# Loop over attention pairs written out, denominators' reciprocals moved to other steps, and work moved from GpSimd to VectorE

**Profile.** One profiled execution on the slowest core, in us unless ns is written; L12 is line 12 of the kernel. 1 busy time (PEld: TensorE's weight loads), 2 busy tenths in 40 slices (PEclk: granted clock), 3 DMA queues, 4 the chain that ended last, 5 costly groups with the idle time before them and its releaser, 6 DMA issues. The chain is left out here.

```text
span 4159.6 us, 54531 instructions
## 1 busy us (share of the span) xinstructions
PE 3902.9 (94%) x17552; PEld 2571.1 (62%) x17552; DVE 1749.0 (42%) x2511; ACT 1848.7 (44%) x1902; POOL 1875.6 (45%) x778
## 2 busy tenths in 40 slices
PE   6999999999987999899999899999999899988999
PEld 5889898898973444454444444444444444446887
DVE  5222213212114555455455455455455455543332
ACT  3212112121125666566566666566566566641111
POOL 1000000000004777688687777677777777770000
PEclk9999999999987999999999999999999999998999
DMA  5333423424347777777777777677677777725554
GB/s 200 129 120 121 146 105 133 145 91 146 106 119 170 161 165 168 162 159 168 160 160 167 153 165 163 147 164 164 150 163 163 155 165 164 158 72 194 192 190 156
DMA packets 522587, 632.09 MB, mean 152 GB/s; under 512 B 291772, under 2 KB 344380, under 8 KB 516600
## 3 DMA queue, kind: packets, MB, share of 16 engines
q1 hardware_dynamic: 500928, 603.39, 56.0%
q10 hardware_dynamic: 21432, 25.81, 2.3%
HBM read 362.48 MB, written 277.59 MB: 154 GB/s over the span
## 5 line engine op out<-in xcount | busy, mean ns | idle before, releaser
L706 POOL TENSOR_TENSOR prob_sum<-prob_sum,prob 128x1024 f32<-128x1024 f32 x576 | 1360.3, 2385 | 381.2 <-ACT prob L800 381.1
L854 DVE TENSOR_REDUCE half_max<-aux 128x1 f32<-128x512 f32 x1504 | 1014.1, 688 | 756.2 <-PE aux L985 753.0
L800 ACT ACTIVATE prob<-ps_s 128x1024 f32<-128x1024 f32 x768 | 776.4, 1025 | 815.1 <-PE ps_s L1023 786.7
L1037 PE MATMUL ps_o<-prob,v 128*64 128x512 f32 x3072 | 761.2, 614 | 17.4 <-issue 17.4
L985 PE MATMUL aux<-shared 128*128 128x512 f32 x1504 | 656.9, 450 | 117.8 <-DVE half_max L854 75.6
L671 POOL MEMSET offs<- 128x128 f32 x1 | 0.2, 205 | 1197.8 <-POOLq L67 1197.8
L985 PEld LDWEIGHTS aux<-shared 128*128 128x128 f32 x1504 | 284.8, 194 | 360.7 <-DVE half_max L854 211.7
L1023 PE MATMUL ps_s<-q_pair,k_crossed 128*128 128x512 f32 x1536 | 496.3, 405 | 0.0
L1023 PE MATMUL ps_s<-q_biased,k_biased 128*128 128x512 f32 x1536 | 491.0, 401 | 0.0
L347 PE MATMUL ps_qkv<-x_hi,w_hi 128*128 128x512 f32 x1152 | 449.8, 390 | 10.2 <-issue 9.2
L347 PE MATMUL ps_qkv<-x_hi,w_lo 128*128 128x512 f32 x1152 | 449.0, 390 | 0.0
(11 more groups left out here) (83 smaller groups left out, 4323.7 us busy)
## 6 DMA issues: line engine op xcount, KB each, us to landing
q_hi_d<-out_slots SPq DMA_DIRECT2D x96, 256.0 KB, 2.1
q_lo_d<-out_slots SPq DMA_DIRECT2D x96, 256.0 KB, 2.3
k_hi_d<-out_slots SPq DMA_DIRECT2D x96, 256.0 KB, 2.1
k_lo_d<-out_slots SPq DMA_DIRECT2D x96, 256.0 KB, 2.3
v_d<-out_slots SPq DMA_DIRECT2D x128, 192.0 KB, 2.0
q_pair<-q_hi_d SPq DMA_DIRECT2D x48, 512.0 KB, 5.0
q_pair<-q_lo_d SPq DMA_DIRECT2D x48, 512.0 KB, 6.6
shared<-q_hi_d SPq DMA_DIRECT2D x48, 512.0 KB, 15.6
```

The lines of the kernel that those rows point to most:

```text
L706: nc.gpsimd.tensor_tensor(prob_sum[:, e, :], prob_sum[:, e, :], prob[:, e, kb % SLOTS, :], ALU.add).then_inc(sums[e], 1)
L800: nc.scalar.activation(prob[:, e, kb % SLOTS, :], ps_s[:, e, :], ACT.Exp).then_inc(exp_done, 1)
L854: nc.vector.reduce_max(half_max[:, t:t + 1], aux[:, BANK[t] * HALF:(BANK[t] + 1) * HALF], AX_X).then_inc(max_done, 1)
L1037: mm = nc.tensor.matmul(ps_o[own[e], cols], v[s][:, kb, own[e]], prob[:, e, kb % SLOTS, cols], start=(kb == 0), stop=(kb == KB - 1))
```

**Timings so far.**

| | before |
|---|---|
| time, median of 3 runs | 4151.14 us (4149.6 to 4160.43) |
| profiled execution | 4161.37 us, span 4159.6 us |
| TensorE matmuls busy | 3902.9 us (94%) |
| VectorE (DVE) busy | 1749.0 us (42%) |
| ScalarE (ACT) busy | 1848.7 us (44%) |
| GpSimd (POOL) busy | 1875.6 us (45%) |
| row maxima `half_max<-aux` on VectorE | x1504, mean 688 ns |
| sums `prob_sum<-prob_sum,prob` on GpSimd | x576, mean 2385 ns |
| w's low parts `q_biased<-offs_low,shared` on GpSimd | x96, mean 2900 ns |

**Task.**

```python
x = x + attention(group_norm(x))      # x: 8 images, 32x32 positions, 768 channels, float32
# attention, 12 heads of 64:
qkv = x @ qkv_w.T + qkv_b
rel_h_attn = einsum('bnhwc,hkc->bnhwk', q5, rel_h)
rel_w_attn = einsum('bnhwc,wkc->bnhwk', q5, rel_w)
bias = (rel_h_attn[..., :, None] + rel_w_attn[..., None, :]).reshape(B, NH, L, L)   # L = 1024
scores = einsum('bnqd,bnkd->bnqk', q, k) * scale + bias
out = einsum('bnqk,bnkd->bnqd', softmax(scores), v)
return out @ proj_w.T + proj_b
```

**Modification.** The loop of `pairs` becomes 48 pairs written one after the other, on every engine. ScalarE issues the load of the denominators at the end of step 2 (was: between the exponentials of step 3), the store of the reciprocals between the exponentials of step 5 (was: end of 4) and their load between those of step 6 (was: end of 5); VectorE inverts at the end of step 4 (was: 3). `w_low` moves from GpSimd, at the start of a pair, to VectorE, in steps 2 and 3. The maximum tiles per step go from 5, 3, 2, 3, 6, 6, 7, 0 to 6, 3, 2, 3, 6, 6, 6, 0. In the last pair VectorE adds the sums of the second head and splits the output weights between them.

```diff
--- before.py
+++ after.py
@@ -464,13 +464,13 @@
 
 
 
-        TILE_AT = (((0, 0), (1, 1), (2, 0), (3, 1), (4, 0)),
+        TILE_AT = (((0, 0), (1, 1), (2, 0), (3, 1), (4, 0), (4, 1)),
                    ((0, 0), (1, 1), (3, 1)),
                    ((1, 1), (3, 1)),
                    ((0, 1), (2, 1), (4, 1)),
                    ((0, 1), (1, 0), (2, 1), (3, 0), (4, 1), (4, 0)),
-                   ((0, 1), (0, 0), (1, 1), (2, 0), (3, 1), (4, 0)),
-                   ((0, 1), (0, 0), (1, 1), (2, 0), (3, 1), (4, 0), (4, 1)),
+                   ((0, 1), (1, 0), (2, 1), (3, 0), (4, 1), (4, 0)),
+                   ((0, 1), (1, 0), (2, 1), (3, 0), (4, 1), (4, 0)),
                    ())
         OFFS_AT = ((1, 2), (2, 0), (2, 4), (3, 3))
         PER_STEP = [len(at) for at in TILE_AT]
@@ -488,12 +488,7 @@
 
         def pairs(engine, pair):
 
-            for n in range(3):
-                pair(n, n)
-            with engine.Fori(0, NIT // 6 - 1) as j:
-                for i in range(6):
-                    pair(6 * j + 3 + i, (3 + i) % 6)
-            for n in range(NIT - 3, NIT):
+            for n in range(NIT):
                 pair(n, n % 6)
 
         def last_in_bank(bank, t):
@@ -671,35 +666,19 @@
             nc.gpsimd.memset(offs[:, 0, 0:P], 0.0).then_inc(memsets, 1)
             nc.gpsimd.memset(ones[:, :], 1.0).then_inc(memsets, 1)
             nc.gpsimd.memset(mx[:, :], 0.0).then_inc(memsets, 1)
-
-            def w_low(n, s, e):
-
-                pool.wait_ge(w_hi_done, 2 * n + e + 1)
-                if positive(SCORES * (n - 1)):
-                    pool.wait_ge(s_done, SCORES * (n - 1))
-                nc.gpsimd.tensor_tensor(by_row(q_biased[s][w_rows, e, :]), w_raw[:, e],
-                                        words(by_row(q_max[s][w_rows, e, :])), ALU.subtract).then_inc(w_lo_done, 1)
-
             pool.wait_ge(memsets, MEMSETS)
-            for e in range(2):
-                w_low(0, 0, e)
-                pool.wait_ge(w_lo_done, e + 1)
 
             def pair(n, i):
 
-                if before(n, NIT - 1):
-                    if positive(n):
-                        for e in range(2):
-                            pool.wait_ge(sums[e], (KB - 1) * n)
-                    for e in range(2):
-                        w_low(n + 1, 1 - i % 2, e)
-                        pool.wait_ge(w_lo_done, 2 * (n + 1) + e + 1)
                 for kb in range(1, KB):
                     for e in range(2):
+                        if n == NIT - 1 and e == 1:
+                            continue
                         pool.wait_ge(exp_done, SCORES * n + 2 * kb + e + 1)
                         if kb == 1:
                             if positive(n):
                                 pool.wait_ge(den_done, n)
+                                pool.wait_ge(sums[e], (KB - 1) * n)
                             nc.gpsimd.tensor_tensor(prob_sum[:, e, :], prob[:, e, 0, :], prob[:, e, 1, :], ALU.add).then_inc(sums[e], 1)
                         else:
                             pool.wait_ge(sums[e], (KB - 1) * n + kb - 1)
@@ -808,8 +787,10 @@
                     exp(n, kb, 0)
                     if kb == 1 and more:
                         copy_offs(n + 2, 0)
-                    if kb == 3 and positive(n):
-                        load_denominators(n - 1)
+                    if kb == 5 and positive(n):
+                        store_reciprocals(n - 1)
+                    if kb == 6 and positive(n):
+                        spread_reciprocals(n - 1)
                     exp(n, kb, 1)
                     if kb == 0 and before(n, NIT - 1):
                         copy_k(n + 1, 1 - s)
@@ -820,10 +801,8 @@
                         store_denominators(n - 1)
                     if kb in (2, 3) and more:
                         copy_offs(n + 2, kb)
-                    if kb == 4 and positive(n):
-                        store_reciprocals(n - 1)
-                    if kb == 5 and positive(n):
-                        spread_reciprocals(n - 1)
+                    if kb == 2 and positive(n):
+                        load_denominators(n - 1)
                     if kb == 5 and before(n, NIT - 1):
                         copy_q(n + 1, 1 - s, (i + 1) % 3)
                     if kb == 6 and more:
@@ -845,6 +824,35 @@
                     dve.wait_ge(h_stored[e], 32 * n)
                 nc.vector.tensor_tensor(offs_low[own[0], e, cols].bitcast(F32R), aux[own[0], at], offs[own[0], e, cols],
                                         ALU.subtract).then_inc(h_lo_out, 1)
+
+            def w_low(n, s, e):
+
+                dve.wait_ge(w_hi_done, 2 * n + e + 1)
+                if positive(SCORES * (n - 1)):
+                    dve.wait_ge(s_done, SCORES * (n - 1))
+                nc.vector.tensor_tensor(by_row(q_biased[s][w_rows, e, :]), w_raw[:, e],
+                                        words(by_row(q_max[s][w_rows, e, :])), ALU.subtract).then_inc(w_lo_done, 1)
+
+            def last_sum(kb):
+                n = NIT - 1
+                dve.wait_ge(exp_done, SCORES * n + 2 * kb + 2)
+                if kb == 1:
+                    dve.wait_ge(den_done, n)
+                    nc.vector.tensor_tensor(prob_sum[:, 1, :], prob[:, 1, 0, :], prob[:, 1, 1, :], ALU.add).then_inc(sums[1], 1)
+                else:
+                    dve.wait_ge(sums[1], (KB - 1) * n + kb - 1)
+                    nc.vector.tensor_tensor(prob_sum[:, 1, :], prob_sum[:, 1, :], prob[:, 1, kb % SLOTS, :],
+                                            ALU.add).then_inc(sums[1], 1)
+
+            def split_wp(k):
+                if k == 0:
+                    dve.wait_ge(k_copied, NIT)
+                    dve.wait_ge(w_in, 32 * NIT)
+                dve.wait_ge(wp_in[k % 4], 16 * (k // 4 + 1))
+                nc.vector.tensor_copy(wp_hi[:, k, :], wp_slots[k % 4]).then_inc(wp_hi_done, 1)
+                dve.wait_ge(wp_hi_done, k + 1)
+                nc.vector.tensor_tensor(wp_lo[:, k, :], wp_slots[k % 4], words(wp_hi[:, k, :]),
+                                        ALU.subtract).then_inc(wp_lo_done, 1)
 
             def row_max(n, t):
 
@@ -885,6 +893,8 @@
             for s in range(2):
                 for e in range(2):
                     nc.vector.tensor_copy(k_biased[s][own[1], e, :], rec[own[1], :]).then_inc(w_hots, 1)
+            for e in range(2):
+                w_low(0, 0, e)
             for c in range(4):
                 h_low(1, c)
             for u in range(2 * KB):
@@ -915,30 +925,30 @@
                         if more:
                             h_low(n + 2, 1)
                         tiles(first + 1, end)
+                        if before(n, NIT - 1):
+                            w_low(n + 1, 1 - i % 2, 0)
                         if more:
                             h_low(n + 2, 2)
                     else:
                         tiles(first, end)
+                        if kb == 3 and before(n, NIT - 1):
+                            w_low(n + 1, 1 - i % 2, 1)
                         if kb == 3 and more:
                             h_low(n + 2, 3)
-                    if kb == 3 and positive(n):
+                    if last and kb > 0:
+                        last_sum(kb)
+                        if kb > 1:
+                            split_wp(kb - 2)
+                    if kb == 4 and positive(n):
                         invert_denominators(n - 1)
                 if before(n, NIT - 1):
                     negate_max(n + 1)
                 if positive(n):
                     normalise(n - 1)
-                if last:
-                    dve.wait_ge(k_copied, NIT)
-                    dve.wait_ge(w_in, 32 * NIT)
-                    for k in range(CB):
-                        dve.wait_ge(wp_in[k % 4], 16 * (k // 4 + 1))
-                        nc.vector.tensor_copy(wp_hi[:, k, :], wp_slots[k % 4]).then_inc(wp_hi_done, 1)
-                        dve.wait_ge(wp_hi_done, k + 1)
-                        nc.vector.tensor_tensor(wp_lo[:, k, :], wp_slots[k % 4], words(wp_hi[:, k, :]),
-                                                ALU.subtract).then_inc(wp_lo_done, 1)
             pairs(dve, pair)
 
             dve.wait_ge(den_done, NIT)
+            dve.wait_ge(o_done, NIT - 1)
             nc.vector.reciprocal(rec[:, :], aux[:, :]).then_inc(last_rec, 1)
             dve.wait_ge(last_rec, 1)
             dve.wait_ge(raw_out, NIT)
```

**Effect.** Run time went down by 2.9%.

| | before | after |
|---|---|---|
| time, median | 4150.9 us | 4032.2 us (4030.3 to 4032.3) |
| ratio to before | | 0.9708, 95% interval 0.9691 to 0.9725 |
| profiled execution, span | 4159.6 us | 4030.4 us |
| TensorE matmuls busy | 3902.9 us (94%) | 3857.6 us (96%) |
| attention, first to last `transpose_max` | 2390.6 us | 2266.7 us |

The kernel is 2.9% faster, 119 us by the medians. The profiled execution of the kernel before took 4161.4 us, 10 us more than the median, so what is read from its trace is on the high side.

A forecast was written before the change was run, and what follows sets the result against it. The prediction took TensorE to set the pace in the attention stage, its matmuls filling about 49.1 of 52 us per pair. Its terms, -58 - 70 + 35 + 25 - 10 - 9 = -87 us, took 4151 to 4064 us, likely 4030 to 4095.

The forecast's parts named there:

- The loop: Attention's loop over six pairs: writing it out ends TensorE's stops, 9 to 10 us a turn, minus 58 us.
- w's low parts on VectorE: Attention: two subtractions a pair between tile maxima, beside GpSimd, push one or two maxima by 0.5 us, plus 25 us.
- The wait for the row maxima: Step 4 of nearly every pair: inverting one step later frees TensorE's wait of about 2 us, minus 70 us.
- The late exponentials: Step 3 on ScalarE: both exponentials wait for the denominators' store, the second some 0.9 us late, plus 35 us.
- The even tiles: Attention's maximum tiles: even steps of six tiles give 0.2 us a pair, minus 10 us.
- The last pair: The end: TensorE waits 8.18 us for GpSimd's sums; with half of them on VectorE, minus 9 us.

**Why the prediction was wrong: the right direction, but a delay that did not come and three mis-sized terms.**

**The cause of the measured gain.** Two things gave it and one took part of it back. Writing out the loop over the pairs gave 76 us: it removed TensorE's pauses at the loop's turns (its six returns to its first pair), and the wait for row maxima became shorter as well. Moving the steps of the reciprocals, the inversion to a step later, removed TensorE's wait for row maxima in step 4 and the lower clock behind it, 91 us. Moving w's low parts (`w_low`, two a pair) from GpSimd to VectorE cost 59 us. Built up one by one from the kernel before, by ratios times 4150.9 us:

| added | time | step | forecast |
|---|---|---|---|
| loop written out | 4074.5 | -76 | -58 |
| reciprocals' moves | 3983.2 | -91 | -70, and +35 for late exponentials |
| even tiles, last pair | 3970.8 | -12 | -10 and -9 |
| w's low parts on VectorE (the whole change) | 4029.7 | +59 | +25 |
| sum | | -121 | -87 |

The first two steps together are some 168 us (4150.9 less 3983.2). Without w's move the kernel takes 3975.7 us by the median; the move alone costs 56.5 us by the medians. Four terms of the forecast failed: 35 us for late exponentials, which cost nothing that shows; 70 us for the wait for row maxima, too low; 58 us for the loop, too low; and 25 us for w's low parts, less than half of their cost.

**The loop** was forecast at 9 to 10 us a turn, 58 us in all, from the matmuls missing in one stretch of 52 us with a turn, which it took for a pair (a pair without a turn takes 50.1 us). Written out alone it gave 76 us. In the traces the six pairs with a turn fell from 57.80 to 49.01 us, 53 us in all, close to the forecast. What the forecast did not have is that the other pairs fell too, by 1.0 us each in the traces, as their wait for row maxima became shorter and the lower clock behind it rarer. The comparison also hid a part of a turn's cost: a pair with a turn lacked the wait in step 4 (6.1 us where the others had 9.2 us). With the loop put back into the finished kernel, where nothing hides it, the kernel took 81.5 us more; there a turn makes its pair 12.1 us longer: 8.0 us of idle time, and most of the rest in 11.4 us at 1.2 GHz, some of them idle.

**The wait for the row maxima** was forecast at 70 us, nearly the 75.3 us that the list of waits gives for it. The mechanism held: VectorE stood before the denominators' load, and with the reciprocals' moves TensorE's wait is gone. (The four moves were made together; that the later inversion is the one that counts is read from the trace, not tested alone.) The size was off for two reasons. With the loop written out there are 44 such waits in the attention instead of 38, as the six pairs with a turn now have one too. And a wait costs more than its own length. One such pair before:

```profile
2278.14 0.63 PE L1023 MATMUL ps_s<-q_biased,k_biased 128*128 128x512 f32 x2
2281.12 0.71 PE L985 MATMUL aux<-shared 128*128 128x512 f32 x1 [2.35 <-DVE half_max L854]
2281.63 1.05 PE L1023 MATMUL ps_s<-q_pair,k_crossed 128*128 128x512 f32 x2
2282.48 0.63 PE L985 MATMUL aux<-shared 128*128 128x512 f32 x1
2282.91 1.05 PE L1023 MATMUL ps_s<-q_biased,k_biased 128*128 128x512 f32 x2
```

```profile
2279.00:2281.12 2.12, 0.00 (x0) 0.00 (x0) 0.85 (x3) 0.98 (x1) 1.51 (x2) 1.00 0.02 6
2281.12:2284.73 3.61, 3.61 (x8) 2.35 (x8) 2.22 (x4) 0.73 (x1) 1.37 (x1) 0.53 0.92 194
```

After 2.35 us of idling the granted clock is 0.53, the level of 1.2 GHz, for the next 3.6 us, and a pair of matmuls takes 1.05 us instead of 0.63. Over the 35 pairs without a turn, step 4 was 9.22 us where 6.1 us is its length without a wait. These 3.1 us are 2.03 us of waiting and half of 2.05 us at the lower clock. With the loop written out alone, a wait was 1.65 us on average and step 4 still 2.0 us longer than the 6.2 us that it has with the reciprocals' moves added. Summed over the pairs this difference in step 4 is 91.6 us, and the moves gave 91. The Trainium skill ("TensorE: Matmul & The Clock Gate", "HAM oscillation — how this bites in real kernels") describes this: a wait that lets the clock gate close makes the work behind it start cold, and half of the throttled time counts as lost. The trace agrees on the pattern: each of the 30 stretches at 1.2 GHz from 1400 us to the last transposition before lies at a wait of 1.3 us or more, turns of the loop included, and there is none after. But not every wait has such a stretch: of the 38 for row maxima, 21 do. Half of the 119.5 us, some 60 us, is the most that the lower level can have cost before, turns of the loop included.

**The late exponentials** were forecast to cost 35 us: the load of the denominators moved ahead of step 3's exponentials, and ScalarE waits for their store there. ScalarE does wait, 70.0 us in 35 times. TensorE waited 1.4 us for exponentials in all. With only that load put back in step 3 the kernel took 4029.6 us against 4032.2, intervals overlapping. The step that failed took the first exponential's delay for the second's and for TensorE's; the second one waits for its scores anyway (0.60 us in the pair looked at).

**w's low parts on VectorE** were forecast at 25 us, from one or two tiles of maxima a pair pushed by 0.5 us. With them back on GpSimd the kernel took 3975.7 us, 56.5 us less. Both steps that hold one got longer: step 3 by 0.47 us and step 4 by 0.66. The first delays the row maximum behind it, the second the last low part of the offsets, and TensorE waits for both. GpSimd's sums became longer too, but TensorE waited only 1.4 us for exponentials, so the cost does not lie there. They take 1.89 to 3.97 us on VectorE, 2.54 us in the median, against 2.90 us on GpSimd, where they filled idle time. The forecast took VectorE's idle time for room, and did not set it against the idle time that GpSimd had.

**The even tiles** were forecast at 10 us. Step 6 fell by 0.58 us and step 0 rose by 0.60: one tile changed its place, and almost no wait went with it. With w on GpSimd in both kernels, the new order of the tiles saves 6.3 us from the first to the last transposition of the row maxima (2214.8 against 2208.5), in one trace of each.

**The last pair** was forecast at 9 us, the 8.18 us for GpSimd's sums. That wait fell to 0.22 us, but from the last transposition to the end only 4.5 us were saved (475.9 against 471.3). VectorE now has sums and splits of the output weights ahead of the inversion, ScalarE must store the reciprocals between two exponentials, and both matter in the last pair:

```profile
3593.48 1.02 ACT L779 ACTIVATE prob<-ps_s 128x1024 f32<-128x1024 f32 x1 [5.01 <-DVE rec_cols L879]
```

```profile
3594.56 0.80 PE L1015 MATMUL ps_s<-q_local,k_local 17*128 17x512 f32 x4 [4.36 <-ACT prob L779]
```

An exponential waits 5.01 us for the inversion, and TensorE 4.36 us for the exponential. What was won behind the last step was half lost in front of it.

**One cause covers another.** In the finished kernel the reciprocals' moves seem to be worth 10 to 13 us, since undoing them gave 4044.7 us; without w's low parts on VectorE they are worth 91. The low parts fill most of the time for which VectorE would stand before the load: with the moves undone it still waited there 17.2 us in all, against 107.5 us before. An undo in the final kernel would have named the wrong part as unimportant.

**What to carry to other kernels.**

Price a wait of TensorE by the length of its step with and without it, not by the list of waits: the slower clock behind the gap stands in no row of that list. Before moving work off an engine, look whether it fills idle time there and what stands behind it at the new place. Where two parts of a change act on the same wait, measure each from the kernel before as well as by undoing it, since either can hide the other.

**What the runs showed of the hardware.**

- A turn of the loop whose body holds six pairs costs TensorE 12.1 us where all else runs almost without waits: two gaps of 4.9 and 3.1 us on average with no named cause, and about 11 us at half clock, partly the same time. 48 pairs written one after the other showed no such gap, and TensorE then ran at the full clock for 2266 us without a break, up to the last pair. At a turn more instructions are loaded: with the loop put back, 7 packets on the two instruction queues from 2028 to 2048 us, at a turn, and 2 from 1900 to 1920 us, between turns. That these loads make the gaps is not shown.
- The length of TensorE's wait alone does not tell whether a stretch at 1.2 GHz follows. In the trace of the kernel before, a wait for row maxima of 1.34 us was followed by one, and a wait of 2.40 us was not; the rows show each wait and the clock (0.52 and 1.00) behind it. Waits of 0.28 and 0.47 us, once each in nearly every pair after, never were. With the loop written out alone, 9 of 44 waits of 1.65 us on average were, 30.7 us at 1.2 GHz.

```profile
2331.91 0.50 PE L985 MATMUL aux<-shared 128*128 128x512 f32 x1 [1.34 <-DVE half_max L854]
...
3470.83 0.50 PE L985 MATMUL aux<-shared 128*128 128x512 f32 x1 [2.40 <-DVE half_max L854]
```

```profile
2332.30:2335.70 3.40, 3.40 (x10) 2.05 (x10) 2.36 (x5) 1.02 (x1) 2.16 (x2) 0.52 1.02 213
3470.80:3475.00 4.20, 4.08 (x16) 1.91 (x16) 3.24 (x5) 1.02 (x1) 2.74 (x2) 1.00 0.92 191
```

- VectorE and GpSimd hold each other up when both read two operands from SBUF. Splitting an output weight took VectorE 3.00 us beside GpSimd's sums and 0.96 us without them. With w's low parts on VectorE, GpSimd's sums took 2650 ns on average instead of 2384, from 1400 to 3480 us: the 129 of them that ran beside a low part took 3.45 us, the 387 others 2.38 us. The Trainium skill ("SBUF — State Buffer", "Who interferes with whom") says that a VectorE instruction with two inputs in SBUF and a GpSimd instruction that reads SBUF contend for a port pair that they share, which is an exclusive lock. The trace agrees that both get longer. The 2 us of difference would fit a GpSimd sum of 2.4 us standing in front; that is argued, not shown.
